# A four-layer graph network on one core: both feed-forward products in fp16 parts, and the order of all engines' work laid out anew

## What was changed

W2 is split, like W1, into two fp16 parts, scaled by 64. ScalarE computes each gelu tile twice from PSUM, in float32 (`p32`) and in fp16 (`ph`); VectorE subtracts the two into the fp16 rest `pl`, as its own part of the feed-forward tile. TensorE takes three fp16 products in place of one in float32: `ph` with both parts of W2, and, a tile later, `pl` with the high part. `ph` and `pl` are rings of six tiles. The scale is taken out when the result is read from `acc`. The weights' parts go to a buffer in device memory with the first pair and are loaded from there later. The steps' places and the places where TensorE begins each tile are given anew for every slot, in tables.

```diff
+FFN_RING = 6
-        w2 = sb("w2", [P, KC, D], F32)
+        w2h, w2l = sb("w2h", [P, KC, D], F16), sb("w2l", [P, KC, D], F16)
+        ph, pl = sb("ph", [P, FFN_RING, HALF], F16), sb("pl", [P, FFN_RING, HALF], F16)
...
                     def contract(T, n):
                         k, half = n % KC, n // KC
-                        s = T % RING
-                        pe.wait_ge(p_made, T + 1)
+                        s = T % FFN_RING
+                        pe.wait_ge(p_made, p_count(T))
                         for c in range(HC):
                             if k == 0:
                                 wait_accumulator(T, half, c)
-                            last = pe.matmul(acc[:, c, 0:D], p32[:, s, c * P:(c + 1) * P], w2[:, k, :],
-                                             start=(k == 0), stop=(k == KC - 1))
+                            for i, wt in enumerate((w2h, w2l)):
+                                pe.matmul(acc[:, c, 0:D], ph[:, s, c * P:(c + 1) * P], wt[:, k, :],
+                                          start=(k == 0 and i == 0), stop=False)
+                        if k >= 1:
+                            contract_low(T - 1, k - 1)
+                        if k == KC - 1:
+                            contract_low(T, k)
+
+                    def contract_low(T, k):
+                        s = T % FFN_RING
+                        pe.wait_ge(pl_made, pl_count(T))
+                        for c in range(HC):
+                            last = pe.matmul(acc[:, c, 0:D], pl[:, s, c * P:(c + 1) * P], w2h[:, k, :],
+                                             start=False, stop=(k == KC - 1))
                         last.then_inc(tile_done, 1)
...
  # ScalarE, a feed-forward tile
                             act.activation(p32[:, s, :], vu[:, T % 2, :], ACT.Gelu, bias=bias, scale=1.0 / WSCALE).then_inc(p_made, 1)
+                            if T >= FFN_RING and PASSES[(T - FFN_RING) // TILES][1] == "ffn":
+                                act.wait_ge(tile_done, T - FFN_RING + 1)
+                            act.activation(ph[:, T % FFN_RING, :], vu[:, T % 2, :], ACT.Gelu, bias=bias, scale=1.0 / WSCALE).then_inc(p_made, 1)
...
  # VectorE, a feed-forward tile
                         if kind == "ffn":
+                            dve.wait_ge(p_made, p_count(T))
+                            if T >= FFN_RING and PASSES[(T - FFN_RING) // TILES][1] == "ffn":
+                                dve.wait_ge(tile_done, T - FFN_RING + 1)
+                            dve.tensor_tensor(pl[:, T % FFN_RING, :], p32[:, T % RING, :], ph[:, T % FFN_RING, :], ALU.subtract).then_inc(pl_made, 1)
                             return
...
  # where TensorE begins tiles: formulas before, a list for each slot after (slot 3 shown)
-FFN_AHEAD = (1, 1, 2, 2)
-COLUMNS_AHEAD = (2,)
-LONG_AHEAD = (3,)
-SHORT_AHEAD = (1, 2)
+    "slot_3": "-2.333 -1.75 -1.5 0.5 1.333 1.667 2.6 4.5 5.5 6.25 6.5 6.75 9.5 10.143 10.714 12.5 13.5 14.25 14.5 15.5 16.5 17.5 18.333 19.5 20.5 21.5 22.5 23.5 24.5 25.5 26.5 27.5",
...
  # a few of the steps' places in the long slots: one table for four slots before, one for each after
-        ("take", ("ffn", "{l}", 0), "D24"),
-        ("max", ("{a}", 0, (0, 1)), "D22"),
-        ("max", ("{a}", 0, (2, 3)), "D23"),
+        ("take", 1, ("ffn", 0, 0), "D23.5"),
+        ("max", 0, (2, 0, (2, 3)), "D5.333"),
+        ("max", 0, (2, 0, (0, 1)), "D6.333"),
```

More of the change, by code:

```diff
@@ L80 @@
[L80 to L97, removed]
@@ new lines @@
+    "second": [
+        ("norm", 0, ("att0", 1), "D4.4 G0.06"),
+        ("cols", 0, (1, (2, 3)), "D0.25"),
+        ("stats", 0, ("att0", 1), "D0.75"),
+        ("diag", 1, (), "D4.2"),
+        ("cols", 0, (1, (4, 5)), "D4.6"),
+        ("s8", 1, (0, 1), "A5.5 P4.75"),
+        ("cols", 0, (1, (6, 7)), "D4.8"),
+        ("rows", 0, (1, 0), "A7.5 P6.5"),
+        ("split", 0, (1, 1), "D6.5"),
+        ("s8", 0, (1, 0), "A8.5 P7.2"),
+        ("split", 0, (1, 0), "D7.333"),
+        ("t", 0, (1, 0), "A11.5 P7.6"),
+        ("take", 1, ("att", 0, 0), "D7.667"),
+        ("clip", 1, (0, 0), "D9.5"),
+        ("elu", 1, (0, 0), "D11.25 A9.5"),
+        ("max", 0, (1, 0, (0, 1)), "D11.5"),
+        ("rows", 0, (1, 1), "A12.333 P11.75"),
+        ("max", 0, (1, 0, (6, 7)), "D11.75"),
+        ("t", 0, (1, 1), "A12.667 P12.333"),
+        ("max", 0, (1, 0, (2, 3)), "D12.333"),
+        ("s8", 0, (1, 1), "A14.333 P12.667"),
+        ("max", 0, (1, 0, (4, 5)), "D12.667"),
+        ("norm", 1, ("att0", 0), "D14.7 G13.06"),
+        ("stats", 1, ("att0", 0), "D14.1"),
+        ("rr", 0, (1,), "A14.667 P14.2"),
+        ("max", 0, (1, 1, (4, 5)), "D14.2"),
+        ("max", 0, (1, 1, (2, 3)), "D14.3"),
+        ("max", 0, (1, 1, (0, 1)), "D14.4"),
+        ("max", 0, (1, 1, (6, 7)), "D14.5"),
+        ("row_term", 0, (1,), "D14.6"),
+        ("cols", 1, (1, (2, 3)), "D14.8"),
+        ("take", 1, ("att", 0, 1), "D14.9"),
@@ new lines @@
+        ("tr", 1, (0, 0), "A7.5 P6.75"),
+        ("take", 0, ("att", 0, 0), "D7.5"),
+        ("norm", 0, ("att0", 0), "D10.667 G8.06"),
+        ("proj", 1, (0, 0), "A10.091 P8.111"),
+        ("proj", 1, (0, 1), "A10.182 P8.222"),
+        ("proj", 1, (0, 2), "A10.273 P8.333"),
+        ("proj", 1, (0, 3), "A10.364 P8.444"),
+        ("proj", 1, (0, 4), "A10.455 P8.556"),
+        ("proj", 1, (0, 5), "A10.545 P8.667"),
+        ("proj", 1, (0, 6), "A10.636 P8.778"),
+        ("proj", 1, (0, 7), "A10.727 P8.889"),
@@ new lines @@
+        ("rows", 1, (0, 0), "A10.818 P9.5"),
+        ("clip", 0, (0, 0), "D9.5"),
+        ("elu", 0, (0, 0), "D10.167 A9.5"),
+        ("rows", 1, (0, 1), "A10.909 P9.75"),
+        ("t", 1, (0, 0), "A11.333 P10.25"),
+        ("stats", 0, ("att0", 0), "D10.333"),
+        ("t", 1, (0, 1), "A11.667 P10.5"),
+        ("split", 1, (0, 0), "D10.5"),
+        ("split", 1, (0, 1), "D10.833"),
+        ("maskT", 1, (2,), "A12.25 P11.333"),
+        ("max", 1, (0, 1, (0, 1)), "D12.167"),
+        ("maskT", 1, (3,), "A12.5 P12.2"),
@@ new lines @@
+        ("clip", 1, (0, 1), "D-0.5"),
+        ("elu", 1, (0, 1), "D1.667 A-0.5"),
+        ("cols", 1, (1, (0, 1)), "D1.333"),
+        ("norm", 1, ("att0", 1), "D6.2 G2.06"),
+        ("stats", 1, ("att0", 1), "D2.5"),
+        ("split", 1, (1, 0), "D4.5"),
+        ("rows", 1, (1, 0), "A6.333 P6.375"),
+        ("cols", 1, (1, (4, 5)), "D6.4"),
+        ("rows", 1, (1, 1), "A6.667 P6.5"),
+        ("cols", 1, (1, (6, 7)), "D6.6"),
+        ("t", 1, (1, 0), "A7.333 P6.625"),
+        ("split", 1, (1, 1), "D6.8"),
@@ new lines @@
+        ("t", 1, (1, 1), "A7.667 P6.875"),
+        ("take", 0, ("att", 1, 0), "D7.5"),
+        ("norm", 0, ("att1", 0), "D11.667 G8.06"),
+        ("stats", 0, ("att1", 0), "D9.5"),
+        ("max", 1, (1, 1, (6, 7)), "D11.333"),
+        ("tr", 0, ("ffn0", 0), "D13.667 A12.5 P11.667"),
+        ("b2", 0, (0, 0), "G12.06"),
+        ("max", 1, (1, 0, (0, 1)), "D12.5"),
+        ("max", 1, (1, 0, (4, 5)), "D13.333"),
+        ("max", 1, (1, 1, (4, 5)), "D14.167"),
+        ("max", 1, (1, 1, (0, 1)), "D14.333"),
@@ new lines @@
+        ("max", 1, (1, 1, (2, 3)), "D14.5"),
+        ("take", 0, ("att", 1, 1), "D14.667"),
+        ("stats", 0, ("att1", 1), "D14.833"),
+        ("norm", 0, ("att1", 1), "D17.5 G15.06"),
+        ("tr", 0, ("ffn0", 1), "D20.333 A20.5 P17.667"),
+        ("b2", 0, (0, 1), "G18.06"),
+        ("max", 1, (1, 0, (6, 7)), "D19.5"),
+        ("max", 1, (1, 0, (2, 3)), "D20.667"),
+        ("row_term", 1, (1,), "D21.5"),
+        ("take", 0, ("ffn", 0, 0), "D23.5"),
+        ("norm", 0, ("ffn0", 0), "D26.5 G24.06"),
@@ new lines @@
+    "slot_4": [
+        ("take", 1, ("ffn", 0, 1), "D-0.5"),
+        ("norm", 1, ("ffn0", 1), "D2.5 G0.06"),
+        ("stats", 1, ("ffn0", 1), "D1.5"),
+        ("s8", 1, (2, 0), "A2.333 P2.333"),
+        ("t", 1, (2, 0), "A2.667 P2.5"),
+        ("cols", 1, (2, (4, 5)), "D4.5"),
+        ("max", 1, (2, 0, (6, 7)), "D6.2"),
+        ("cols", 1, (2, (6, 7)), "D6.4"),
+        ("rows", 1, (2, 1), "A6.5 P6.429"),
+        ("split", 1, (2, 1), "D6.6"),
+        ("t", 1, (2, 1), "A7.333 P6.714"),
+        ("max", 1, (2, 0, (2, 3)), "D6.8"),
+        ("s8", 1, (2, 1), "A7.667 P6.857"),
+        ("take", 0, ("att", 2, 0), "D7.5"),
+        ("norm", 0, ("att2", 0), "D11.667 G8.06"),
+        ("stats", 0, ("att2", 0), "D9.5"),
+        ("b2", 0, (1, 0), "G11.06"),
+        ("tr", 0, ("ffn1", 0), "D14.286 A12.5 P11.25"),
+        ("max", 1, (2, 1, (6, 7)), "D11.333"),
+        ("max", 1, (2, 1, (2, 3)), "D12.5"),
+        ("norm", 0, ("att2", 1), "D17.5 G14.06"),
+        ("max", 1, (2, 1, (4, 5)), "D14.143"),
+        ("max", 1, (2, 0, (0, 1)), "D14.429"),
+        ("max", 1, (2, 0, (4, 5)), "D14.571"),
+        ("take", 0, ("att", 2, 1), "D14.714"),
+        ("stats", 0, ("att2", 1), "D14.857"),
+        ("max", 1, (2, 1, (0, 1)), "D15.5"),
+        ("b2", 0, (1, 1), "G17.06"),
+        ("tr", 0, ("ffn1", 1), "D18.667 A19.5 P17.333"),
```

(260 more changed lines are left out.)

731 lines of the change are left out of this document (318 added, 413 removed), and 13 rows, old and new, of the table BEGIN.

## The program it belongs to

```python
for l in range(3):                                   # x: (8, 1024, 256)
    si = x @ attn_w[l, :d]; sj = x @ attn_w[l, d:]
    scores = si[:, :, None] + sj[:, None, :] + attn_b[l]
    scores = jnp.where(scores >= 0, scores, 0.2 * scores)
    scores = jnp.where(mask, scores, -jnp.inf)
    attn = jax.nn.softmax(scores, axis=-1)
    agg = jnp.einsum('bij,bjd->bid', attn, x)
    h = layernorm(x + agg, g1[l], beta1[l])
    # W1: 256 x 1024, W2: 1024 x 256, all float32
    ff = jax.nn.gelu(h @ W1[l] + b1[l], approximate=False) @ W2[l] + b2[l]
    x = layernorm(h + ff, g2[l], beta2[l])
```

## The kernel as it stood

| | |
|---|---|
| time of the profiled execution | 3792.48 us |
| its span in the trace | 3790.7 us |
| PE (TensorE matmul) busy | 3417.6 us, 90% |
| DVE (VectorE) busy | 2693.8 us, 71% |
| ACT (ScalarE) busy | 1348.4 us, 36% |
| POOL (GpSimd) busy | 287.0 us, 8% |
| mean granted clock of TensorE | 0.97 |
| groups of L1104, the hidden product (2304 matmuls of 512 columns, fp16) | 458.1 + 291.0 us |
| group of L1117, the second product (3072 records of 256 columns, float32) | 726.6 us |
| group of L1218, the gelu (384, 128x512) | 262.2 us |

### Profiler output for the unedited kernel

How to read it: one execution, slowest core, us unless ns; L and a number is a source line. 1 busy time by engine, 2 the same in 40 slices (tenths; PEclk the granted TensorE clock), 3 DMA queues, 4 the chain that set the end, 5 groups by cost and what they waited for, 6 DMA issues and landing times. The chain is left out here.

```text
span 3790.7 us, 47281 instructions
## 1 busy us (share of the span) xinstructions
PE 3417.6 (90%) x16372; PEld 2449.4 (65%) x16372; DVE 2693.8 (71%) x8258; ACT 1348.4 (36%) x2340; POOL 287.0 (8%) x214
## 2 busy tenths in 40 slices
PE   3899999998889999998788999999888899999986
PEld 2567676666666777666565677666665667766665
DVE  3677676786677766777758776678766877767876
ACT  2433333334443333323453333333344333333343
POOL 0000010100000100110000100011000000001100
PEclk9999999999999999999999999999999999999998
DMA  4200101011100000011110000001010000000000
GB/s 123 73 1 1 34 1 34 1 67 34 34 12 1 1 23 1 34 34 35 45 34 1 1 23 1 34 1 67 1 56 23 1 1 23 1 23 1 1 1 23
DMA packets 49789, 85.52 MB, mean 23 GB/s; under 512 B 5744, under 2 KB 36880, under 8 KB 49552
## 3 DMA queue, kind: packets, MB, share of 16 engines
q1 hardware_dynamic: 49552, 82.50, 6.6%
HBM read 70.96 MB, written 11.53 MB: 22 GB/s over the span
## 5 line engine op out<-in xcount | busy, mean ns | idle before, releaser
L1063 PE MATMUL acc<-feat,p 128*128 128x258 f32 x4096 | 1019.1, 395 | 38.2 <-DVE feat L1409 16.1
L1063 PEld LDWEIGHTS acc<-feat,p 128*128 128x128 f32 x4096 | 804.5, 198 | 215.4 <-issue 64.4
L1493 DVE SCALAR_TENSOR_TENSOR xt<-s_row,n8t,vu 128x512 f32<-128x512 f32 x768 | 561.3, 746 | 391.4 <-PE vu L1042 290.1
L1209 ACT ACTIVATE p<-xt,st 128x512 f32<-128x512 f32 x640 | 453.9, 721 | 1074.0 <-DVE xt L1493 1060.4
L1117 PE MATMUL acc<-w,p 128*128 128x256 f32 x3072 | 726.6, 379 | 5.5 <-DVE x_cur L1411 5.4
L1117 PEld LDWEIGHTS acc<-w,p 128*128 128x128 f32 x3072 | 582.6, 190 | 117.0 <-issue 8.9
L1320 DVE CUSTOM_DVE_ANT_0 junk<-t_row,mask 128x512 bf16<-128x512 f32 x640 | 402.2, 686 | 189.8 <-ACT t_row L1176 189.4
L1104 PE MATMUL vu<-yT,w1h 128*128 128x512 f16 x1536 | 458.1, 380 | 7.0 <-issue 4.8
L1230 POOL TENSOR_TENSOR rstd<-vare,neg_half 128x4 f32<-128x4 f32 x160 | 174.3, 1089 | 3389.0 <-DVE vare L1371 3389.0
L1037 PE MATMUL vu<-maskT,ident_big 128*128 128x512 fp8e4 x768 | 300.3, 391 | 108.7 <-DVE xt L1493 95.7
L1218 ACT ACTIVATE p<-vu,b1c 128x512 f32<-128x512 f32 x384 | 262.2, 683 | 305.8 <-PE vu L1104 303.9
(11 more groups left out here) (142 smaller groups left out, 3404.4 us busy)
## 6 DMA issues: line engine op xcount, KB each, us to landing
adj_sb<-in_adj_dram SPq DMA_DIRECT2D x64, 512.0 KB, 4.2
w<-in_L_gnn_W_dram SPq DMA_DIRECT2D x12, 1024.0 KB, 7.9
x_in<-in_x_dram SPq DMA_DIRECT2D x8, 1024.0 KB, 5.5
out_dram<-x_cur SPq DMA_DIRECT2D x16, 512.0 KB, 2.9
w1h<-w_split SPq DMA_DIRECT2D x9, 512.0 KB, 3.2
w1l<-w_split SPq DMA_DIRECT2D x9, 512.0 KB, 4.2
adj_sb<-in_L_gnn_W_dram SPq DMA_DIRECT2D x3, 1024.0 KB, 6.6
w_split<-w1h SPq DMA_DIRECT2D x3, 512.0 KB, 2.6
```

What stands on the lines that cost most here:

```text
L1063: last = pe.matmul(acc[:, c, 0:R], p32[:, s, c * P:(c + 1) * P], moving(g, a)[:, j, :], start=(j == 0), stop=(j == NC - 1 and a not in (0, ...
L1209: act.activation(p32[:, s, :], xt[:, A % RING, :], ACT.Exp, bias=t_j).then_inc(p_made, 1)
L1493: dve.scalar_tensor_tensor(out=xt[:, A % RING, :], in0=s8_row[g][:, half * HALF:(half + 1) * HALF], scalar=n8t[g][:, j:j + 1], in1=vu[:, T ...
```

## Expected

TensorE was taken as the limit in the feed-forward slots: 3792 us, less 161 of its work, plus 40 lost to VectorE's subtractions, zero for the new order, gave 3671 us, between 3590 and 3770 with 8 chances in 10.

## Timing with the edit

The edit saved 7.9% of the run time.

The changed kernel takes 3491.15 us (median of four runs, 3489.31 to 3493.78) against 3793.3 us: a ratio of 0.9207 with a 95% interval of 0.9191 to 0.9223, 302 us less. The forecast was 3671 us with 3770 and 3590 as its bounds; the gain is two and a half times the forecast's 121 us.

A forecast was written before the change was run, and what follows sets the result against it.

The forecast's parts named there:

- What TensorE saves: Second feed-forward product: twelve fp16 matmuls take 1.30 us in place of 1.72, on 384 tiles 161 us off the path.
- What VectorE's subtractions give back: Feed-forward slots: 263 us of added subtractions displace VectorE's steps and TensorE waits, losing a quarter of the gain, 40 us.
- The forecast's slower case: Long slots: VectorE becomes the limit, all 263 us land on the path against 161 gained, about 3894 us; slower, 0.10.
- The new order: counted as zero: Slots of one pass, TensorE busy 12.85 of 20 us: new order may win or lose, counted zero, most of the range.

## Afterwards

### Why the prediction was wrong

The forecast was 3671 us, 121 us of gain; the kernel took 3491.15 us, 302 us of gain. Of the twelve slots through which a pair of graphs goes, slots 2 to 7 are the long ones, with a feed-forward pass; sums by slots are over the four pairs.

**What TensorE saves: right.** The forecast had twelve fp16 matmuls of 256 columns take 1.30 us in place of 1.72 in each of 384 tiles, 161 us. The matmuls start 0.109 us apart in the changed kernel and twelve take 1.31 us. With the new order in place the fp16 parts take slot 4 of the second pair from 90.5 to 84.6 us, 5.9 of the 6.7 us that 16 tiles promise.

**What VectorE's subtractions give back: the size held roughly, but only in the new order.** The forecast put 40 us on it. With the order as it now is, exchanging the float32 product for the fp16 parts takes the kernel from 3626.8 to 3491.2 us: 136 of 161 us arrive, 25 are lost. In the order of before the same exchange makes the kernel 243 us slower, 4037.6 us. The forecast's slower case, 3894 us, in which all 263 us of subtractions land on the path, named the right engine; but the cause that it gave, the sum of VectorE's work, does not hold. VectorE is busy 72% of the span of the 4037.6 us kernel, against 84% in the fast one. Most of the cost is where TensorE's releases stand in VectorE's order: the read of `acc` that TensorE waits for stood behind a subtraction that waits 4.2 us for the gelu, 4.5 us of steps for the other graph and a second subtraction. Moving just that chain ahead of the subtractions, with all the work kept, took that kernel from 4037.6 to 3888.0 us, 150 us less.

**The new order: counted as zero, and this is the step that failed.** Alone, with the float32 product, the new order takes 3626.8 us, 167 us less than before. That is more than the whole forecast gain and the main cause of the miss: 167 of the 181 us between the forecast and the measured gain, the other 14 or so being the 25 us that were lost in place of 40. In that kernel TensorE's idle time is 232 us, against 373 before. The row of a short slot that the forecast quoted, TensorE busy 12.85 of 20 us and VectorE 16.85, already showed that TensorE stood idle for 7 of 20 us with neither engine full; that row is from slot 10, the one that gained most, 63 us. In the feed-forward windows that it quoted TensorE is busy 98 to 100% and an order can gain little: slots 2 to 6 came out 7.5 us longer with the order alone. The short slots went from 1435 to 1312 us and the last long slot, 7, from 403 to 367 us in four pairs.

**Main cause of the outcome.** Two changes, of which the second needs the first. The new order gives 167 us by itself, 141 us of it waits of TensorE taken away, most of them in the short slots, and the fp16 parts give 136 us on top of it; without it they cost 243 us. So the order is worth 546 us to the kernel with fp16 parts (4037.6 to 3491.2), and the trace's split, 162 us in the slots with a feed-forward pass and 141 us elsewhere, is not a split by cause: 29 us of the 162 are the order's.

**Inside the order**, two parts were undone one at a time in the changed kernel. Scaling the columns of the last attention one VectorE tile later costs 111 us, nearly all in slots 10 and 11, where TensorE waits for the scaled columns; putting the second graph's preparation for the last attention back into slot 10 costs 71 us, all in that slot. These are costs inside the new order and not shares of its 167 us: together they are more than the 98 us that the two slots had gained. A third move in slot 10 was not tried: the 24 mask instructions for the next pairs, which VectorE executed there, now stand in slots 8 and 9. Nor were the steps' places parted from the places where TensorE begins tiles. Which places won slot 7 (37 us), slot 0 (31 us) and the start (14 us) was not tried either.

**The 25 us that the fp16 parts lose in the new order** lie for the most part in slot 7: with the fp16 parts it is 9 us shorter in four pairs than with the new order alone, where 64 tiles promise 27. VectorE is busy 84.0 of 88.2 us there in the second pair; that it is the limit is read from the trace and not tested.

### What to carry to other kernels

A step added to an engine that executes in a fixed order can cost more than its duration: everything behind it waits until its own input is ready. Before adding one, list what other engines wait for behind it, and see what else those releases would be moved past: here the moved chain held up the split of the score columns in its turn (a wait of 19.5 us in sum became 114.5). And where a diff changes the work and the order, price the order from the windows in which no engine is near 100% busy: their idle time bounds what an order can win, and here it lay mostly in other stages than the changed work did.

### What the runs showed of the hardware

The clock can add to a wait: in the kernel with the fp16 parts in the old order a wait of 4.9 us was followed by matmuls twice as far apart (0.21 us against 0.109) at a granted clock of 0.50, and the mean granted clock of the whole run was 0.938, against 0.97 before and 0.977 after. TensorE's busy time in slot 4 was 84.9 us there and 82.3 us in the changed kernel, for the same matmuls, so about 2.6 us of the 11.3 us between the two slots (95.9 and 84.6) is the lower clock, by this estimate, and most of the rest is waiting.
